# Segment sums by four long scans along the free axis in place of an addition per edge (graph attention and a feed-forward chain, one core)

### What is the reference?

```
h = x @ W                                   # n, 4, 64
e = leaky_relu(a_src[src] + a_dst[dst])     # per edge and head
m = segment_max(e, dst)
num = exp(e - m[dst]);  denom = segment_sum(num, dst)
out = segment_sum(num / denom[dst] * h[src], dst)
x = x + relu(out + bias)
for _ in range(30):                         # the feed-forward chain, on layernorm(x)
    y = y + 0.01 * tanh(y); y = y * sigmoid(y)
    y = layernorm(y) * ln_w + ln_b; y = y @ fW.T + b
x = x + y
```

### Which lines change?

The 13 products and 13 additions of a step become four products, one per head, that write the messages to PSUM with the columns innermost (p, h, f, t), and four scans of 65 x 13 = 845 elements, one per head, that run through all features of the head; keep is 0 at each feature's first column, and the carried sum is put into the first column by one small addition. The scans write to a new tile RS. ScalarE copies RS back into the rows of G, one head at a time, spreads keep over the 65 features, and takes the carried sums from RS. The sums of step k-1 are scanned in the turn of step k. The store of a step becomes one transfer instead of two. The tiles of the weights' preparation now share RS's memory, the PSUM banks are one tile, and z, fw, el and keep are double instead of fourfold. The gathers are unchanged. The diff, cut:

```diff
-        W = sb("W", [P, 2, C])
-        W2 = sb("W2", [P, 2, WID])
-        W2c = sb("W2c", [P, 2, WID])
-        attb = sb("attb", [P, 2, C])
-        wprod = sb("wprod", [P, 2, 2, C])
+
+        RS = sb("RS", [P, H, HR, T])
+        flat = RS[:, :, :, :].rearrange("p h f t -> p (h f t)")
+        ends = [0, *itertools.accumulate((2 * C, 2 * WID, 2 * WID, 2 * C, 4 * C))]
+        assert ends[-1] <= SUMS * T
+        W, W2, W2c, attb, wprod = [flat[:, a:b] for a, b in zip(ends, ends[1:])]
+        W, W2, W2c, attb = [m.rearrange("p (k n) -> p k n", k=2) for m in (W, W2, W2c, attb)]
+        wprod = wprod.rearrange("p (k a n) -> p k a n", k=2, a=2)
...
-        keep = sb("keep", [P, R, T])
+
+        keep = sb("keep", [P, 2, HR, T])
+        carried = sb("carried", [P, 2, SUMS])
         reset = sb("reset", [P, R, H * L + 1])
-        z = sb("z", [P, R, H, T])
+        z = sb("z", [P, 2, H, T])
         lz = sb("lz", [P, R, H * L])
-        fw = sb("fw", [P, R, H * L])
+        fw = sb("fw", [P, 2, H * L])
         bm = sb("bm", [P, R, H * L])
-        el = sb("el", [P, R, H * L])
+        el = sb("el", [P, 2, H * L])
         decay = sb("decay", [P, R, H])
-        carried = sb("carried", [P, 2, SUMS])
-
-        bank = [pb(f"bank{i}") for i in range(8)]
+
+        psum = ctx.enter_context(nc.psum_tensor("psum", [P, 8 * 512], F32))
+        bank = [psum[:, i * 512:(i + 1) * 512] for i in range(8)]
         HB = 4
         ps_xt, ps_h, ps_last, ps_b = bank[0:2], bank[2:2 + HB], bank[6], bank[7]
-        MB = 6
-        LEAD = 4
-        ps_m, ps_w = bank[0:MB], bank[MB:MB + 2]
+        assert SUMS * T <= 7 * 512
+        ps_m, ps_w = psum[:, 0:SUMS * T].rearrange("p (h f t) -> p h f t", h=H, t=T), bank[7][:, 0:H * L]
 
...
-            def store_head(k):
-
-                sp.wait_ge(s_max, k + 1)
-                sp.wait_ge(s_half, k + 1)
-                store_rows(k, 0, HALF)
-
-            def store_tail(k):
-
-                if k == STEPS - 1:
-                    sp.wait_ge(s_sums, STEPS)
-                else:
-                    sp.wait_ge(s_carried, k + 2)
-                store_rows(k, HALF, T)
-
             for k in range(R, STEPS + R):
                 if k < STEPS:
                     load_idx(sp, k)
-                store_head(k - R)
-                store_tail(k - R)
+
+                sp.wait_ge(s_max, k - R + 1)
+                sp.wait_ge(s_rows, H * (k - R + 1))
+                sp.dma_start(sums[0:EPAD, :].rearrange("(p c) f -> p c f", c=CW)[:, (k - R) * T:(k - R + 1) * T, :],
+                             G[:, k % R, :, :]).then_inc(s_st[k % R], 16)
...
+            def bounds(k):
+
+                u = k % R
                 nc.scalar.activation(by_head(reset[:, u, 0:H * L])[:, :, 1:L],
                                      ZC[:, k * T:(k + 1) * T].unsqueeze(1).to_broadcast([P, H, T]), ACT.Copy)
-                nc.scalar.activation(keep[:, u, :], KEEP[:, k * T:(k + 1) * T], ACT.Copy).then_inc(s_keep, 1)
-
-            def weights(i, u):
-                act.wait_ge(s_el, i * R + (u + 1))
+                wait_count(act, s_sums, H * (k - 1))
+                nc.scalar.activation(keep[:, k % 2, :, 1:T], KEEP[:, k * T + 1:(k + 1) * T].unsqueeze(1).to_broadcast([P, HR, T - 1]),
+                                     ACT.Copy).then_inc(s_keep, 1)
+
+            def weights(k):
+                u = k % R
+                act.wait_ge(s_el, k + 1)
+                nc.scalar.activation(ps_w, el[:, k % 2, :], ACT.Exp).then_inc(s_w, 1)
+                nc.scalar.activation(decay[:, u, :].unsqueeze(2), by_head(el[:, k % 2, :])[:, :, 0:1], ACT.Exp)
                 nc.scalar.activation(by_head(lz[:, (u + 1) % R, :])[:, :, 0:1], by_head(bm[:, u, :])[:, :, T:L], ACT.Copy)
-                nc.scalar.activation(ps_w[u % 2][:, 0:H * L], el[:, u, :], ACT.Exp).then_inc(s_w, 1)
-                nc.scalar.activation(decay[:, u, :].unsqueeze(2), by_head(el[:, u, :])[:, :, 0:1], ACT.Exp)
                 nc.scalar.activation(G[:, u, :, SUMS:ROW], by_head(bm[:, u, :])[:, :, 1:L].rearrange("p h t -> p t h"),
                                      ACT.Copy).then_inc(s_max, 1)
 
-            def carry(i, u):
-                k = i * R + u
-                if k == 0:
-                    return
-                act.wait_ge(s_sums, k)
-                act.wait_ge(s_max, k + 1)
-                for h in range(H):
-                    last = nc.scalar.activation(carried[:, u % 2, h * HR:(h + 1) * HR], G[:, (u - 1) % R, T - 1, h * HR:(h + 1) * HR],
-                                                ACT.Copy, scale=decay[:, u, h:h + 1])
-                last.then_inc(s_carried, 1)
-
-            act.wait_ge(s_init, 1)
-            stages = [(bounds, 0), (weights, 1), (carry, 1)]
-            turns(act, TURNS, schedule(stages, R), written=TURNS)
-            drain(stages, R, STEPS)
-            act.wait_ge(s_sums, STEPS)
+            def carry(k, h):
+
+                if h == 0:
+                    act.wait_ge(s_max, k + 1)
+                act.wait_ge(s_sums, H * (k - 1) + h + 1)
+                nc.scalar.activation(carried[:, k % 2, h * HR:(h + 1) * HR].unsqueeze(2), RS[:, h, :, T - 1:T], ACT.Copy,
+                                     scale=decay[:, k % R, h:h + 1]).then_inc(s_carried, 1)
+
+            def sums_rows(k, h):
+                act.wait_ge(s_sums, H * k + h + 1)
+                nc.scalar.activation(G[:, k % R, :, h * HR:(h + 1) * HR], RS[:, h, :, :].rearrange("p f t -> p t f"),
+                                     ACT.Copy).then_inc(s_rows, 1)
+
+            bounds(0)
+            bounds(1)
+            for k in range(STEPS + 1):
+                if k:
+                    sums_rows(k - 1, 0)
+                    sums_rows(k - 1, 1)
+                if k < STEPS:
+                    weights(k)
+                if k:
+                    sums_rows(k - 1, 2)
+                    for h in range(H):
+                        if k < STEPS:
+                            carry(k, h)
+                    sums_rows(k - 1, 3)
+                if 0 < k < STEPS - 1:
+                    bounds(k + 1)
+            act.wait_ge(s_rows, H * STEPS)
+            act.wait_ge(s_max, STEPS)
             nc.scalar.activation(tail[:, :], G[:, R - 1, T - 1, :], ACT.Copy).then_inc(s_tail, 1)
 
...
-            def message(t):
-                def one(i, u):
-                    if t == 0:
-                        dve.wait_ge(s_w, i * R + (u + 1))
-                    elif t == LEAD - 1:
-                        wait_count(dve, s_sums, i * R + u)
-                    w = by_head(ps_w[u % 2][:, 0:H * L])[:, :, 1 + t:2 + t].to_broadcast([P, H, HR])
-                    ch.add(v.tensor_tensor(ps_m[(u * T + t) % MB][:, 0:SUMS].rearrange("p (h f) -> p h f", h=H),
-                                           G[:, u, t, 0:SUMS].rearrange("p (h f) -> p h f", h=H), w, ALU.mult))
-                    at["m", t] = ch.mark()
-                return one
-
-            def add(t):
-                def one(i, u):
-                    k = i * R + u
-                    if t == 0:
-                        dve.wait_ge(s_carried, k + 1)
-                        ch.wait(at["m", 0])
-                        before = carried[:, u % 2, :]
-                    else:
-                        if t == HALF:
-                            dve.wait_ge(s_half, k + 1)
-                            ch.wait(at["m", t])
-                        else:
-                            ch.wait(max(at["m", t], at["s", t - 1]))
-                        before = G[:, u, t - 1, 0:SUMS]
-                    ins = v.scalar_tensor_tensor(out=G[:, u, t, 0:SUMS], in0=before, scalar=keep[:, u, t:t + 1],
-                                                 in1=ps_m[(u * T + t) % MB][:, 0:SUMS], op0=ALU.mult, op1=ALU.add)
-                    if t == T - 1:
-                        ins.then_inc(s_sums, 1)
-                    elif t == HALF - 1:
-                        ins.then_inc(s_half, 1)
-                    else:
-                        ch.add(ins)
-                        at["s", t] = ch.mark()
-                return one
-
-            logits = {3: logit_sum, 4: logit_leaky, 5: max_forward, 6: max_backward, 7: below_max}
-            stages = [(message(t), 1) for t in range(LEAD)]
-            for t in range(T):
-                stages.append((add(t), 1))
-                if t + LEAD < T:
-                    stages.append((message(t + LEAD), 1))
-                if t in logits:
-                    stages.append((logits[t], 0))
-            turns(dve, TURNS, schedule(stages, R), ch, written=TURNS)
-            drain(stages, R, STEPS)
+                done["bm"] = ch.mark()
+
+            def below_max(k):
+                u = k % R
+                ch.wait(done["bm"])
+                v.tensor_tensor(el[:, k % 2, :], lz[:, u, :], bm[:, u, :], ALU.subtract).then_inc(s_el, 1)
+
+            def messages(k, h):
+                u = k % R
+                if h == 0:
```

(137 more changed lines are left out.)

### What does the profiler show before the change?

One profiled execution on the slowest core, in us unless ns is written; L12 is line 12 of the kernel. 1 busy time (PEld: TensorE's weight loads), 2 busy tenths in 40 slices (PEclk: granted clock), 3 DMA queues, 4 the chain that ended last, 5 costly groups with the idle time before them and its releaser, 6 DMA issues. The chain is left out here.

```text
span 3969.8 us, 54165 instructions
## 1 busy us (share of the span) xinstructions
PE 1670.9 (42%) x9142; PEld 1460.4 (37%) x9142; DVE 2921.2 (74%) x9532; ACT 1614.8 (41%) x3942; POOL 3180.0 (80%) x3312
## 2 busy tenths in 40 slices
PE   4200000000000000000000039999999999999997
PEld 3200000000000000000000028888888888888886
DVE  7456666666666666666666579888888888888887
ACT  5111111111111111111111287777777777777775
POOL 6777777777777777777777589999999999999996
PEclk9655555555555555555555569999999999999998
DMA  8266666666666666666666410000000000000001
GB/s 263 96 197 215 216 219 218 216 218 219 217 216 214 215 217 219 217 216 219 218 216 215 160 48 1 0 0 0 0 0 0 0 0 0 0 0 0 0 0 65
DMA packets 145296, 491.47 MB, mean 124 GB/s; under 512 B 52073, under 2 KB 53354, under 8 KB 145060
## 3 DMA queue, kind: packets, MB, share of 16 engines
q0 software_dynamic: 84624, 235.32, 21.5%
q1 hardware_dynamic: 59044, 254.17, 17.3%
q10 hardware_dynamic: 1536, 1.18, 0.1%
HBM read 254.95 MB, written 236.40 MB: 124 GB/s over the span
## 5 line engine op out<-in xcount | busy, mean ns | idle before, releaser
L545 POOL DMA_INDIRECT G<-haug,idx x1612 | 1533.3, 951 | 493.2 <-issue 464.3
L1322 PE MATMUL ps_g<-WT,S 128*128 128x256 f32 x5880 | 1394.1, 380 | 0.0
L1322 PEld LDWEIGHTS ps_g<-WT,S 128*128 128x128 f32 x5880 | 1059.6, 190 | 113.4
L1038 POOL TENSOR_TENSOR S<-Hs,S 128x512 f32<-128x512 f32 (+1 forms) x750 | 938.4, 1251 | 3.4 <-ACT S L1109 3.2
L1298 PE MATMUL ps_x<-tdiag,ones 128*128 128x512 f32 x2 | 2.1, 1142 | 2086.9 <-DVE tdiag L1142 2086.9
L1251 DVE SCALAR_TENSOR_TENSOR Hs<-ps_g,r,b 128x256 f32 (+1 forms) x1470 | 683.5, 465 | 186.1 <-PE ps_g L1322 175.2
L1298 PEld LDWEIGHTS ps_x<-tdiag,ones 128*128 128x128 f32 x2 | 0.5, 310 | 2087.2 <-DVE tdiag L1142 2087.2
L783 DVE SCALAR_TENSOR_TENSOR G<-G,keep,bank 128x260 f32<-128x260 f32 x1488 | 711.7, 478 | 13.3
L457 ACT ACTIVATE lz<-bm 128x4 f32<-128x4 f32 x124 | 26.0, 210 | 1587.8 <-DVE el L755 1587.8
L764 DVE TENSOR_TENSOR bank<-G,bank 128x260 f32<-128x260 f32 x1612 | 655.7, 428 | 0.4 <-ACT bank L458 0.4
L1047 POOL TENSOR_TENSOR r<-cve,half_neg 128x2 f32<-128x2 f32 (+1 forms) x750 | 525.5, 701 | 146.8 <-DVE cve L1243 122.9
(11 more groups left out here) (149 smaller groups left out, 998.1 us busy)
## 6 DMA issues: line engine op xcount, KB each, us to landing
sums<-G SPq DMA_DIRECT2D x124, 924.0 KB, 4.4
sums<-G SPq DMA_DIRECT2D x124, 792.0 KB, 4.3
G<-haug,idx POOLq DMA_INDIRECT x1612, 3.2
haug<-G SPq DMA_DIRECT2D x7, 924.0 KB, 4.9
own<-haug SPq DMA_DIRECT2D x7, 924.0 KB, 4.6
X<-x SPq DMA_DIRECT2D x7, 784.0 KB, 26.1
out<-X SPq DMA_DIRECT2D x7, 784.0 KB
adz<-G SPq DMA_DIRECT2D x4, 830.5 KB, 38.4
```

The lines of the kernel that those rows point to most:

```text
L545: pool.indirect_dma_start(out=G[:, u, t, :], out_offset=None, in_=haug[:, :], in_offset=bass.IndirectOffsetOnAxis(ap=idx[:, u, t:t + 1], a ...
L1038: g.tensor_tensor(h1[:, u, 0:w * C], chunk_rows(Hs, j0 + u, w), th[:, u, 0:w * C], ALU.add).then_inc(s_add, 1)
L1322: last = nc.tensor.matmul(ps_g[u][:, a * C:(a + 1) * C], h2T[:, u, (a * 2 + k) * P:(a * 2 + k + 1) * P], WT[:, k, :], start=(k == 0), stop ...
```

### How fast was the old version?

| | |
|---|---|
| time before, median (lowest to highest) | 3972.88 us (3971.68 to 3973.63) |
| profiled execution, its own time | 3971.65 us |
| its span | 3969.8 us |
| busy share: GpSimd, VectorE, PE, ScalarE | 80%, 74%, 42%, 41% |
| steady part of the gather stage, 700 to 1200 us: busy GpSimd, VectorE, ScalarE | 378.13, 325.32, 59.36 us |
| the additions L783 over the program | 711.7 us in 1488 instructions of 478 ns |
| the products L764 over the program | 655.7 us in 1612 instructions of 428 ns |

### Did it help?

The edit hardly moved the run time (+0.36%).

The changed kernel took 3986.97 us in the median of nine runs (3985.02 to 3988.45), against 3972.68 us (3971.02 to 3975.57, nine runs) for the kernel before: 14.3 us slower, a ratio of 1.0036 with a 95% interval of 1.0025 to 1.0046. The profiled execution took 3990.92 us itself, 4 us above that median, and has a span of 3989.1 us; that of the kernel before has 3969.8 us.

What follows compares the result with a forecast made beforehand. GpSimd's gathers were taken to bound the steps at 16.3 us each, hiding VectorE's work. Only the end was to grow, by some 8 us (VectorE's turn, four scans, a copy, a whole store), giving 3981 us, range 3974 to 4000.

Steps and rivals of the forecast that it cites:

- Gathers set the pace, and the steps hide the work: Gather stage: 13 gathers on GpSimd take 16.3 us a step, while VectorE needs 13 to 15.7 us, still under that.
- The scans: VectorE, each step: 845 elements at 2.13 ns each make 1.85 us, four 7.4 us.
- ScalarE's copies: ScalarE, each step: copies back stay under 10 us, even at 273 ns for 52 elements.
- The products: VectorE, each step: 3380 elements in four pieces, taken as 3.9 us, or 6.5 us with the long stride's cost.
- the upper case: VectorE's four products at 6.5 us a step, if the long stride costs some 0.7 ns an element, as in z.
- Long scans holding up the gathers: Rival in the gather stage: 4060 to 4300 us; 12% together with strides pushing VectorE beyond 16.3 us.
- The end: Last z to last row's gather, 21.1 us before: nothing hides VectorE there, so some 8 us more.
- The 124 steps keep their pace: Gather stage: steps stay at GpSimd's 16.3 us, since VectorE and ScalarE stay under it; nothing added there.

### Why was the prediction right, and where its sum was short?

The prediction was that the kernel gets slower by about 8 us, to 3981 us with a range of 3974 to 4000, because the gathers hide all the steps and only the end of the stage grows. Measured were 3986.97 us against 3972.68, 14.3 us more. The direction, the place and the range held (it had given 57% to slower by over 0.2%; it was 0.36%); the sum was too small by 6 us.

**The main cause.** The time is lost at the end of the gather stage. From the issue of the last gather to the fetch of the last row it takes 36.2 us where it took 24.5, 11.6 us more, and nothing hides it: four scans, a transposed copy and one whole store of 13 rows follow VectorE's turn there, which is itself longer. With the last of the 124 steps alone put back to 13 additions and a store in two parts the kernel took 9.9 us more than before instead of 14.3; with that, products that read contiguously (without the gathered features), and twelve gathers allowed in flight instead of six, 3.1 us more.

**Gathers set the pace, and the steps hide the work: right.** Gathers are 946 ns each before and after, and a step lasts 16.3 us. VectorE's turn grew from at most 11.3 us to 15.0 us. With nine gathers a step instead of 13, so that four columns work on old rows, the two kernels were 452 us apart (3376.08 and 3828.42 us, one run each); with thirteen it was 14.3. VectorE had waited 343.6 us for gathers in 1000 us, and waits 77.6 now. The margin left is 1.3 us a step; by the runs with nine gathers, whatever a turn takes beyond that would show in each of the 124 steps.

**The scans: right.** The long scan of the preparation took 2.13 ns an element from one start to the next; 845 elements were to take 1.85 us, four 7.4 us. They took 1.90 us each as the profile counts them, and four in a row 7.33 us.

**ScalarE's copies: right, but not by the rate given.** The copies of a step were to stay under 10 us "even at the 273 ns for 52 elements" of a transposed write. Per element that is 5.25 ns, and 3380 elements would make 17.7 us, more than a step. The four copies take 6.6 us, 1662 ns each or 1.97 ns an element. Most of the 273 ns goes with the instruction and not with its elements: a ScalarE copy of four elements takes 193 ns.

**The products: the upper case was the true one.** They were put at 3.9 us, or 6.5 if the stride of 264 numbers (1056 bytes) costs what it seemed to cost in the small logit addition, 0.7 ns an element. Four take 6.38 us. With a contiguous source one takes 1030 ns instead of 1670, which is 0.76 ns an element for the stride. A small instruction with the same access had nearly the right number in it. The Trainium skill, in SBUF — State Buffer, section "Door 1: The DMA port swizzle", says that SBUF has 16-byte lines and that each access that crosses to a new line pays a penalty. It gives no figure for it; here, with a stride of 1056 bytes, it was 0.76 ns an element.

**Long scans holding up the gathers: rightly set aside.** Beside the preparation's scans, which read both inputs from SBUF, gathers took 3.1 us. The new scans and products read one input from SBUF and one from PSUM, and beside them gathers took the same 0.95 us. By the Trainium skill (the same page, "Who interferes with whom") a VectorE instruction with at most one input in SBUF, outside the two-port modes, doesn't contend with GpSimd; the trace agrees, 946 ns in 799 gathers.

**The end: right in kind, short by 3.6 us.** The prediction added up, from the last z (VectorE's first instruction on a step's gathered rows) to the fetch of the last row, VectorE's last turn at 13 to 15 us, four scans at 7.4, a copy at 1.5 and a store 1.5 us longer: some 8 us more than before. It became 30.8 us instead of 21.1, 9.7 more: the turn and its waits 15.06 us, the scans 7.33, the rest of the copy 1.7, and from the end of the last copies to the fetch 6.7 us instead of 4.8. So 1.7 of the missing 3.6 us are in these terms, most of it the turn, which came out at its upper case with the products.

The other 2 us are a term that it left out, ahead of z. The last z came 5.4 us after the last gather's issue instead of 3.4. The step before had its gathers landed 6.7 us after the issue of the last, with the store of 1716 KB issued beside it, and VectorE, with 1.3 us of slack a step, had not caught up. That the store is what delays them is borne out by the trace: gathers issued within 1 us after such a store land after 6.6 us in the median, after a half store in the kernel before 4.6 us, and well ahead of any store 2.8 us in both kernels. No run changed the store alone.

**The steps cost about 3 us: not foreseen.** "The 124 steps keep their pace" was right to 0.15% only, which is a fifth of what the change costs. The mean interval between gathers went from 1.2505 to 1.2523 us, 3 us over 1600 gathers. A gather waits for the one six before it, issued 7.5 us earlier at this pace. Behind a store of 1716 KB, which takes 6.7 us to land where 924 KB took 4.4, that one is at times not there: two intervals of 2.1 us where the longest had been 1.32, both some 8 us behind a store. The profile puts only the first of the two down to a gather. With twelve allowed in flight the mean is 1.2506 us and those two are gone; the two kernels measured with twelve have 1.2501 and 1.2506, the three with six 1.2520 to 1.2526. The time itself fell by 1.6 us against before, too little to be sure of by itself; the statement rests on the traces.

The 11.6 and 3 us make 14.6, near the 14.3 measured. The two profiled spans differ by 4.7 us more than that, before the first gather, in step 0 and behind the fetch, and these parts vary from one execution to another in either kernel.

### What carries over to other kernels?

As long as an engine's turn stays under another engine's pace, busy time removed from it or added to it shows mainly at the end of the stage (here 11.6 of 14.3 us): count the chain from the last transfer's landing to the next stage's first instruction, with the landing itself. Before work is regrouped into few large instructions for throughput, see whether the last step can keep the finer form: with additions column by column and the store in two parts there, the first part goes out during the later additions, and the end was 4.3 us shorter. See also what one large store does to the small transfers beside it: here 2 us at the end and about 3 in the steps went with it. And the slack that a hidden change eats is worth naming: here a later kernel with faster gathers would find VectorE at 15.0 us a step instead of at most 11.3.

### What did the hardware show that was not expected?

- VectorE's scan over 845 elements with the data in PSUM takes 1902 ns, 2.25 ns an element; over 1612 elements with the keep factors and the data in SBUF it takes 3492 ns (median), 2.17 an element. A product of the same size from a contiguous source takes 1030 ns. A scan pays for an addition and a product in one pass, but at nearly twice the time of a plain product.
- A long VectorE instruction with two inputs in SBUF held back the issue of gathers whether it was a scan or a product. After the gather stage, in the kernel before (start, duration):

```profile
2250.55 2.02 DVE L1195 TENSOR_TENSOR Hs<-S,partw 128x1792 f32<-128x1792 f32 x1
...
2250.79 2.59 POOL L1009 DMA_INDIRECT S<-sums,end_idx  x1 [0.30 <-issue]
```

  The gather that began beside the product lasted until 0.8 us after its end, against 0.95 us for its neighbours, as gathers did beside the scans of the preparation (3.1 us). The Trainium skill, SBUF — State Buffer, "Who interferes with whom", infers that such a product doesn't stall the writing of descriptors; here the gather was stalled. The same section states that a VectorE instruction with two SBUF inputs contends with a GpSimd instruction that reads SBUF. The gather reads its row numbers there, which would fit, but no run here tells whether that is the reason.
- ScalarE copies 845 elements out of a transposed view in 1662 ns, 1.97 ns an element; spreading 780 elements with the innermost ones adjacent took it 858 ns, 1.10 ns.
